# V's bias added by VectorE instead of a matmul, and the second tiles' low probabilities on GpSimd

### What is the reference?

```python
def proj(W, bias):
    y = jnp.tanh(states @ W + bias)
    return y.reshape(b, s, h, d).transpose(0, 2, 1, 3)
q, k, v = (proj(Wq, bq), proj(Wk, bk), proj(Wv, bv))
alpha = jnp.einsum('bhqd,bhkd->bhqk', q, k) / jnp.sqrt(jnp.float32(d))
alpha = jax.nn.softmax(jnp.where(causal, alpha, jnp.finfo(jnp.float32).min), axis=-1)
ctx = jnp.einsum('bhqk,bhkd->bhqd', alpha, v).transpose(0, 2, 1, 3).reshape(b, s, h * d)
x = _layernorm(x + jnp.tanh(ctx @ Wo + bo))
...
x = _layernorm(x + experts(x))
```

### What does the change do?

V's bias was split in two rows and added by a matmul with a matrix of ones, ahead of the three products of every V unit. Now the bias is loaded into all 128 rows, VectorE adds it while it copies the unit from PSUM to SBUF, and ScalarE's tanh reads that copy. In the other part, the low part of the second tiles' probabilities (512 columns) is computed on GpSimd, behind the mask and the root of that group. Contexts wait for both engines. In the groups' order VectorE's addition stands ahead of its low probabilities.

```diff
@@ -314,7 +313,7 @@
                     at = n * HD + h * HALF
                     sp.dma_start(stage[:, at:at + HALF], w[:, h * HALF:(h + 1) * HALF]).then_inc(wqkv_loaded[n][h], 16)
                     if h == 0 and n == 1:
-                        sp.dma_start(bv_row[:], bv.rearrange("(o n) -> o n", o=1)).then_inc(bv_loaded, 16)
+                        sp.dma_start(bv_all[:], bv.partition_broadcast(P)).then_inc(bv_loaded, 16)
             sp.dma_start(stage[:, 3 * HD:4 * HD].rearrange("p (c d) -> p c d", c=C),
                          Wo.rearrange("(c p) d -> p c d", p=P)).then_inc(wout_loaded, 16)
             sp.dma_start(x_all[:, BLOCK_TILES:, :], x_tiles[:, BLOCK_TILES:, :]).then_inc(x_loaded[1], 16)
...
@@ -404,6 +400,13 @@
                     v = probs[:, par, start:end].rearrange("p (n q) -> p n q", q=step)[:, :, 0:P]
                     pool.affine_select(out=v, in_=v, compare_op=ALU.is_ge, fill=0.0, base=0,
                                        pattern=[[0, 4], [1, P]], channel_multiplier=-1).then_inc(probs_masked, 1)
+
+            def low_probs(g):
+
+                cols = slice(2 * BLOCK, 3 * BLOCK)
+                pool.wait_ge(p_hi_ready, 2 * g + 2)
+                pool.tensor_tensor(p_lo[:, g % 2, cols], probs[:, g % 2, cols], p_hi[:, g % 2, cols],
+                                   ALU.subtract).then_inc(probs_ready[1], 1)
 
             def root(b, inner):
...
@@ -426,6 +429,7 @@
                     root(s - 1, 0)
                 if s >= 1 and i == 5:
                     root(s - 1, 1)
+                low_probs(k)
                 if s >= 2 and 1 <= i <= 4:
                     scatter(s - 2, i - 1)
             for t in range(BLOCK_TILES):
...
@@ -455,10 +459,9 @@
 
             def tanh_v(m):
 
-                b, n = work("v", m)
-                act.wait_ge(work_filled[b], n)
+                act.wait_ge(v_summed, m + 1)
                 wait(act, v_split, m - 1)
-                act.activation(v32[:, m % 2, :], ps_work[:, b, :], ACT.Tanh).then_inc(work_drained[b], 1)
+                act.activation(v32[:, m % 2, :], v_sum[:, m % 2, :], ACT.Tanh).then_inc(v_done, 1)
 
             def exp_scores(g):
...
@@ -609,12 +612,15 @@
                                   w_hi[n][:, h * HALF:(h + 1) * HALF],
                                   ALU.subtract).then_inc((wq_split, wk_split, wv_split)[n], 1)
 
-            def split_bv(h):
-
-                cols = slice(h * HALF, (h + 1) * HALF)
-                link(dve.tensor_copy(bv_parts[0:1, cols], bv_row[:, cols]))
-                dve.tensor_tensor(bv_parts[32:33, cols], bv_row[:, cols], bv_parts[0:1, cols],
-                                  ALU.subtract).then_inc(bv_split, 1)
+            def add_bv(m):
+
+                b, n = work("v", m)
+                half = slice(m % 8 // 4 * HALF, (m % 8 // 4 + 1) * HALF)
+                dve.wait_ge(work_filled[b], n)
+                dve.tensor_tensor(v_sum[:, m % 2, :], ps_work[:, b, :], bv_all[:, half],
+                                  ALU.add).then_inc(work_drained[b], 1)
+                dve.wait_ge(work_drained[b], n)
+                dve.sem_inc(v_summed, 1)
 
             def split_xT(blk, src, cols):
...
@@ -643,18 +649,17 @@
                 dve.tensor_tensor(ctxn[:, g % 2].rearrange("p t h d -> p h t d"), c[:, :, :, 0:DH],
                                   rden[:].broadcast_to([P, 2, BLOCK_TILES, DH]), ALU.mult).then_inc(ctx_normed, 1)
 
-            def low_probs(g, part):
-
-                cols = (slice(0, 2 * BLOCK), slice(2 * BLOCK, 3 * BLOCK))[part]
-                dve.wait_ge(p_hi_ready, 2 * g + part + 1)
+            def low_probs(g):
+
+                cols = slice(0, 2 * BLOCK)
+                dve.wait_ge(p_hi_ready, 2 * g + 1)
                 dve.tensor_tensor(p_lo[:, g % 2, cols], probs[:, g % 2, cols], p_hi[:, g % 2, cols],
-                                  ALU.subtract).then_inc(probs_ready, 1)
+                                  ALU.subtract).then_inc(probs_ready[0], 1)
 
             def split_v(m):
 
-                b, n = work("v", m)
                 t, heads = m % 4, slice(m % 8 // 4 * C, (m % 8 // 4 + 1) * C)
-                dve.wait_ge(work_drained[b], n)
+                dve.wait_ge(v_done, m + 1)
                 src, hi = v32[:, m % 2, :].rearrange("p (h d) -> p h d", d=DH), v_hi[:, t, heads, 0:DH]
                 link(dve.tensor_scalar(hi, src, VALUE_FACTOR, None, ALU.mult))
                 dve.scalar_tensor_tensor(out=v_lo[:, t, heads, :], in0=src, scalar=VALUE_FACTOR, in1=hi,
...
@@ -790,11 +795,10 @@
             split_first_xT()
             low_weights(0, 0)
             low_weights(1, 0)
-            dve.wait_ge(bv_cleared, 1)
+            low_weights(2, 0)
             dve.wait_ge(bv_loaded, 16)
-            split_bv(0)
-            low_weights(2, 0)
-            split_bv(1)
+            for m in value_units(-1):
+                add_bv(m)
             for m in value_units(-1):
                 split_v(m)
             low_weights(2, 1)
...
@@ -823,8 +827,10 @@
                     drain_beside(k)
                 if k >= 2:
                     low_ctx(k - 2)
-                low_probs(k, 0)
-                low_probs(k, 1)
+                for m in value_units(k):
+                    if m < GROUPS:
+                        add_bv(m)
+                low_probs(k)
                 for m in value_units(k):
                     if m < GROUPS:
                         split_v(m)
...
@@ -992,16 +998,12 @@
                 blk, t, half = m // 8, m % 4, m % 8 // 4
                 if m in (0, 4):
                     pe.wait_ge(wv_split, 1 + half)
-                    pe.wait_ge(bv_split, 1 + half)
-                if m == 0:
-                    pe.wait_ge(consts_ready, 2)
                 if m % 8 == 0:
                     pe.wait_ge(xT_split, 2 * (blk + 1))
                 b = fill_work("v", m)
                 toks, cols = slice(t * P, (t + 1) * P), slice(half * 512, (half + 1) * 512)
-                pe.matmul(ps_work[:, b, :], ones_rows[:], bv_parts[:, cols], start=True, stop=False)
                 product3(ps_work[:, b, :], (xT_hi[:, blk % 2, toks], xT_lo[:, blk % 2, toks]),
-                         (w_hi[2][:, cols], w_lo[2][:, cols]), start=False).then_inc(work_filled[b], 1)
+                         (w_hi[2][:, cols], w_lo[2][:, cols])).then_inc(work_filled[b], 1)
 
             def scores(g):
...
@@ -1033,9 +1035,12 @@
             def contexts(g):
 
                 pair, par = g % 8, g % 2
+                if g == 0:
+                    pe.wait_ge(consts_ready, 2)
                 if pair % 4 == 0:
                     pe.wait_ge(v_split, g // 4 * 4 + 4)
-                pe.wait_ge(probs_ready, 2 * (g + 1))
+                pe.wait_ge(probs_ready[0], g + 1)
+                pe.wait_ge(probs_ready[1], g + 1)
                 wait(pe, beside_drained, slots_before[g + 1])
                 wait(pe, ctx_normed, g)
                 for bb in range(2):
```

More of the change, by code:

```diff
@@ L111, in attention_moe @@
         ones = sb("ones", [P, P], BF16)
-        ones_rows = sb("ones_rows", [P, P], F32R)
         region = sb("region", [P, E])
@@ L120, in attention_moe @@
         small = sb("small", [P, P])
-        bv_parts = sb("bv_parts", [P, HD], F32R)
+        bv_all = sb("bv_all", [P, HD])
+        v_sum = sb("v_sum", [P, 2, 512])
         b2_all = sb("b2_all", [P, E, D])
@@ L141, in attention_moe @@
         aT = sb("aT", [P, BLOCK])
-        bv_row = sb("bv_row", [1, HD])
         y = sb("y", [P, BLOCK_TILES, D])
@@ L215, in attention_moe @@
         bv_loaded = sem("bv_loaded")
-        bv_cleared = sem("bv_cleared")
         small_loaded = sem("small_loaded")
@@ L224, in attention_moe @@
         wv_split = sem("wv_split")
-        bv_split = sem("bv_split")
+        v_summed = sem("v_summed")
         wout_split = sem("wout_split")
@@ L235, in attention_moe @@
         p_hi_ready = sem("p_hi_ready")
-        probs_ready = sem("probs_ready")
+        probs_ready = [sem(f"probs_ready{n}") for n in range(2)]
         v_split = sem("v_split")
+        v_done = sem("v_done")
         ctx_ready = sem("ctx_ready")
@@ L375, in _ @@
                                pattern=[[-1, P]], channel_multiplier=1).then_inc(ident_ready, 1)
-            pool.memset(bv_parts[:].bitcast(F32), 0.0).then_inc(bv_cleared, 1)
             link(pool.memset(fill[:], 0.0))
@@ L396, in _ @@
             link(pool.memset(eps[:], EPS))
-            link(pool.memset(ones_rows[:].bitcast(F32), 1.0))
             pool.nop().then_inc(consts_ready, 1)
```

### What does the profiler show before the change?

How to read it: one execution, slowest core, us unless ns; L and a number is a source line. 1 busy time by engine, 2 the same in 40 slices (tenths; PEclk the granted TensorE clock), 3 DMA queues, 4 the chain that set the end, 5 groups by cost and what they waited for, 6 DMA issues and landing times.

```text
span 323.5 us, 7469 instructions
## 1 busy us (share of the span) xinstructions
PE 281.4 (87%) x2798; PEld 235.4 (73%) x2798; DVE 234.1 (72%) x654; ACT 228.3 (71%) x430; POOL 97.0 (30%) x136
## 2 busy tenths in 40 slices
PE   7789899999999999989999999987787209999970
PEld 6568678888888878868777887766566209999970
DVE  0869976677879896877988787775736614899981
ACT  3499877888888787878878779874354205988860
POOL 5022211311134221152523115224033310355453
PEclk9999999999999999999999999998978557999995
DMA  6669999940000000000000000000000034566610
GB/s 201 193 174 354 296 267 272 274 97 0 2 2 2 0 2 3 1 19 10 8 2 2 1 2 27 0 11 2 0 18 19 17 129 151 172 204 203 207 38 1
DMA packets 31719, 27.37 MB, mean 85 GB/s; under 512 B 1771, under 2 KB 25270, under 8 KB 31684
## 3 DMA queue, kind: packets, MB, share of 16 engines
q1 hardware_dynamic: 30306, 24.72, 27.7%
q0 software_dynamic: 1248, 2.14, 2.0%
q10 hardware_dynamic: 130, 0.04, 0.1%
HBM read 9.46 MB, written 11.78 MB: 66 GB/s over the span
## 4 chain that ended last, share of the span: by engine, by line
PE 52%; DVE 18%; ACT 12%; issue 7%; POOL 5%; DMA 3%; SPq 2%; POOLq 0%; DVEq 0%; ACTq 0%
PE ps_scores L1227 6%; DVE p_lo L650 6%; PE ps_scores L1020 5%; PE ps_work L967 4%; ACT p_hi L475 4%; PE ps_work L962 4%; PE ps_work L968 3%; PE ps_scores L1014 3%; PE ps_work L969 3%; PE ps_scores L1238 3%; ACT probs L468 3%; PE ps_proj L1238 3%; PE ps_ctx L1049 2%; DMA slots<-pay,slot_i 2%; PE ps_ctx L1051 2%
## 5 line engine op out<-in xcount | busy, mean ns | idle before, releaser
L405 POOL TENSOR_SCALAR_AFFINE_SELECT probs<-probs 128x512 f32<-128x512 f32 x64 | 44.4, 716 | 113.8 <-ACT probs L468 113.7
L650 DVE TENSOR_TENSOR p_lo<-probs,p_hi 128x1024 f16<-128x1024 f32 x64 | 58.7, 959 | 9.8 <-ACT p_hi L475 9.7
L468 ACT ACTIVATE probs<-ps_scores,log_factor 128x1024 f32<-128x1024 f32 x64 | 54.2, 900 | 14.4 <-PE ps_scores L1014 14.3
L475 ACT CAST p_hi<-probs 128x1024 f16<-128x1024 f32 x64 | 50.2, 837 | 5.8 <-POOL probs L405 5.8
L1020 PE MATMUL ps_scores<-w2T 64*128 64x256 f32 x256 | 50.2, 389 | 0.0
L1049 PEld LDWEIGHTS ps_ctx<-v_hi,p_hi 128*128 128x128 f16 x384 | 34.9, 98 | 14.5 <-DVE p_lo L650 7.0
L1014 PEld LDWEIGHTS ps_scores<-w2T 64*128 64x128 f32 x256 | 35.5, 186 | 13.2 <-issue 11.7
L1049 PE MATMUL ps_ctx<-v_hi,p_hi 128*128 128x65 f16 x384 | 38.9, 196 | 5.1 <-DVE p_lo L650 4.0
L453 ACT ACTIVATE w2T<-ps_work,small 128x512 f32<-128x512 f32 x64 | 40.8, 696 | 2.9 <-PE ps_work L969 2.8
L1014 PE MATMUL ps_scores<-w2T 64*128 64x128 f32 x256 | 42.0, 284 | 0.0
L573 ACT ACTIVATE w2n<-ps_scores,w1n 128x128 f32<-128x128 f32 x92 | 26.3, 368 | 22.3 <-PE ps_scores L1227 21.9
(11 more groups left out here) (179 smaller groups left out, 660.1 us busy)
## 6 DMA issues: line engine op xcount, KB each, us to landing
slots<-fill SPq DMA_DIRECT2D x4, 2244.0 KB, 21.4
w1n<-wb SPq DMA_DIRECT2D x23, 259.0 KB
w2n<-in_L_ffn_w_dram SPq DMA_DIRECT2D x1, 2048.0 KB, 15.1
w2n<-slots SPq DMA_DIRECT2D x23, 66.0 KB, 2.0
x_all<-in_L_attn_states_dram SPq DMA_DIRECT2D x1, 768.0 KB, 9.1
wb<-in_L_attn_Wq_dram SPq DMA_DIRECT2D x2, 256.0 KB, 4.4
wb<-in_L_attn_Wk_dram SPq DMA_DIRECT2D x2, 256.0 KB, 4.7
wb<-in_L_attn_Wv_dram SPq DMA_DIRECT2D x2, 256.0 KB, 5.1
```

The source lines that it names most:

```text
L405: pool.affine_select(out=v, in_=v, compare_op=ALU.is_ge, fill=0.0, base=0, pattern=[[0, 4], [1, P]], channel_multiplier=-1).then_inc(probs ...
L468: act.activation(probs[:, g % 2, cols], ps[:, cols], ACT.Exp, scale=DH ** -0.5, bias=log_factor[:]).then_inc(exp_done, 1)
L475: act.copy(p_hi[:, g % 2, cols], probs[:, g % 2, cols]).then_inc(p_hi_ready, 1)
L650: dve.tensor_tensor(p_lo[:, g % 2, cols], probs[:, g % 2, cols], p_hi[:, g % 2, cols], ALU.subtract).then_inc(probs_ready, 1)
```

### How long did it take before?

| what | before |
|---|---|
| time, median of 3 (lowest to highest) | 326.24 us (326.11 to 328.62) |
| the profiled execution: its time, its span | 325.65 us, 323.5 us |
| busy over the span: TensorE, VectorE, ScalarE, GpSimd | 281.4, 234.1, 228.3, 97.0 us |
| busy in 60 to 120 us: the same four | 60.00, 48.03, 50.73, 15.12 us |
| busy in 120 to 180 us | 58.94, 47.46, 46.87, 18.62 us |
| busy in 180 to 240 us | 52.96, 43.57, 41.62, 16.08 us |
| TensorE waiting for VectorE's low probabilities, 60 to 240 us | 3.5 us, 3 times |

### What did the forecast say?

TensorE was taken to set the pace in the middle of the attention stage: 326.2 us, less 6 us of saved bias matmuls, plus 10.9 us of holds, gave 331.1 us; predicted 331 us, 326 to 337 in 8 cases of 10.

### Faster or slower?

The kernel now needs 8.1% more time.

| | before | after |
|---|---|---|
| median (lowest to highest) | 327.03 us (326.11 to 328.62) | 353.69 us (352.76 to 355.11) |
| span of the profiled execution | 323.5 us | 351.1 us |

The ratio is 1.0815, with a 95% interval of 1.0763 to 1.0868: 26.7 us slower, where 4.8 us had been forecast.

What follows compares the result with a forecast made beforehand.

Steps and rivals of the forecast that it cites:

- holds of TensorE: Sixth groups of blocks 1, 2 and 3: contexts wait for GpSimd's subtraction behind the second root; together 10.9 us lost.
- its saving: V units: 32 bias matmuls of 0.23 us leave TensorE, 7.4 us, counted as 6 us gained.
- The first two holds: Groups 13 and 21: GpSimd delivers the low probabilities late, holding contexts by 4.7 and 4.4 us.
- the third: Group 29: a hold of about 3.8 us swallows TensorE's 1.98 us wait one group later, leaving 1.8 us.
- VectorE's load per group stays: Each group: VectorE trades a 0.68 us pass over 512 columns for a bias addition of the same size.
- The start: Kernel start: bias split (1.0 us) goes, two additions before V's tanh and a 512 KB load come; counted as nothing.
- TensorE sets the pace in the middle: Attention stage: TensorE busy all 60.00 us from 60 to 120 us; about a fifth of the stretch not bound by it.
- The strongest counter-case: Whole kernel: later TensorE waits vanish, half of each hold returns, all 7.4 us of matmuls are saved: 324.3 us.

### Why was the prediction wrong?

It gave 331 us (326 to 337), slower; the kernel went from 327.03 to 353.69 us. The direction was right, the size was not: 4.9 us of loss were added up, 10.9 for holds of TensorE less 6 for its saving, and 26.7 us came. Of the 21.8 us between, 3.5 are the holds, 3.5 a scatter that was not foreseen, and 14.7 the bias's part, put at a gain of 6 us where 8.7 us of loss remain with both orders mended.

**The main cause was foreseen, and it is the larger part.** GpSimd works in order, and in the sixth group of blocks 1, 2 and 3 its new subtraction stands behind a root that waits for statistics which VectorE takes late in that group. TensorE's contexts need the subtraction and stood still for 4.80, 5.15 and 3.95 us. With the subtraction put ahead of that root, and nothing else changed, the kernel took 339.31 us: 14.4 of the 26.7 us. I had 10.9 us for it. The first two holds, forecast at 4.7 and 4.4 us, measured 4.80 and 5.15; the 4.7 was partly luck, as it was counted from the end of VectorE's pass (108.07 us) and not from where contexts had begun (108.64 us), which would have given 4.2. For the third I had 1.8 us: 3.8 of hold, less 1.98 for a wait one group later that it would swallow. The hold was 3.95 us and that wait stayed, at 1.73 us; with the order mended it was 2.44 us, so 0.7 us were swallowed. From group 12 to group 31 the order alone cost 13.1 us between the two profiled executions; why the changed kernel also took about 3 us longer from there to its first expert matmul (39.9 against 36.6 us) is not shown. The clock is not the missing part. TensorE's granted clock was 0.52 in the 5 us behind the second hold, and the next group took 8.18 us where it had taken 6.89; but with the subtraction ahead of the root, no hold and the clock at 1.00, it took 8.01 us, of which TensorE was busy for 6.75.

**"VectorE's load per group stays" is the step that failed.** It was counted from the length of two instructions (0.68 us out, 0.68 us in), so that TensorE's 6 us were to be a clean gain, and three things were left out.
- The bias half, with both subtraction passes on VectorE, took 336.88 us, 9.9 us more than before. 8.0 us of it is the addition's load: without the wait for it, an addition of the same size gave 331.64 us and none at all 323.68 us. Almost all of that load was paid after group 11. The pass that moved to GpSimd was to pay for it. It did not: in the changed kernel VectorE was busy for 256.5 us and not 234.1, since operations that read only SBUF grew while GpSimd worked (V's cast from 433 to 853 ns, the 1024-column subtraction from 1.22 to 1.49 us). With the pass moved and V's bias left to its matmul, VectorE was busy for 39.74 of the 50 us from 50 to 100 us, against 35.56 in the kernel before. With the two orders on GpSimd mended the whole change took 335.77 us, about as much as the bias half alone, and VectorE was busy for 35.86 of the 40 us from 140 to 180 us, against 36.15 with the bias half alone: what moving the pass took off VectorE, its longer operations put back on.
- 4.6 us are left for a new wait. ScalarE's tanh of V now waits for VectorE (15.1 us in 19 places in the changed kernel), and the next group's exp stands behind that tanh. I had priced the addition and left out who stands behind it. The many waits cost little each: between the runs with and without the wait, 3.5 us stand at group 2 and only 1.1 us come after it. At the start one wait of 3.22 us, with the bias half alone, stands before an exp that began 3.8 us later than in the kernel before; but 2.9 of the 3.5 us are there at group 0, where three executions of the same instructions scatter by 2.2 us, so the 4.6 us are not shown to be the wait alone.
- The start was put at nothing. With the bias loaded into 128 rows (512 KB) and no addition at all, ScalarE waited 2.2 us for Wv, which it had not done, and contexts of group 2 began 1.1 us later than before, which is within the scatter of single starts.

**"TensorE sets the pace in the middle" held for less than I took.** I counted 6 us for 32 matmuls of 0.23 us. Without them, and with no addition in their place, the kernel gained 2.7 us (323.68 against 326.35), the later start included. From group 2 to group 11 contexts came 2.1 us earlier relative to the kernel before, 0.23 us a group; from there to group 28 0.1 us was gained, at group 31 another 1.1, and TensorE's busy time in 140 to 180 us fell from 39.03 to 37.55 of 40 us. TensorE was busy for 39 of 40 us there, and less work for it still left the time from group 11 to group 28 as it was.

**Not foreseen: the scatter behind the subtraction.** VectorE's layer norm waits until the last scatter has read its rows. With the subtraction in front, the scatter left later, and VectorE stood still for up to 5.1 us (9.3 us in all, 1.9 before, 4.4 with the bias half alone). Putting those scatters ahead as well gave 3.5 us more, 335.77 us.

So the 26.7 us are 14.4 us of order at the root, 3.5 us of order at the scatter, and 8.7 us that remain with both mended; the bias half alone, at 9.9 us, is enough to account for these. How much the operations that VectorE and GpSimd slow in each other cost in the changed kernel is not shown by a run of its own: with GpSimd's subtraction alone and the bias still a matmul (347.11 us) they cost nothing up to group 11, where VectorE had room. The strongest counter-case, that the holds would be half made good later, did not occur: the lag behind the kernel before was larger at groups 14, 22 and 30 than right at the holds (7.5, 16.4 and 25.1 us against 6.6, 15.1 and 24.0).

### What carries over to other kernels?

Work that moves to an engine with little to do joins that engine's order: look at every instruction that stands ahead of it there and at what each waits for, and at everything that now stands behind it. Moving an operation between two others also chains their engines: price the wait of the next engine, and of what stands behind that wait, besides the operation. And before a matmul's length is counted as a gain, ask in which stretch nothing else would then be in the way; here it came in over 9 of 32 groups and, for a last 1.1 us, at the end.

### What did the hardware show?

- GpSimd's subtraction of two 128x512 tiles took 1141 ns at the least and 2244 at the most, VectorE's cast of V 415 to 1400, its 1024-column subtraction 1216 to 2157, the mask 624 to 1612. In the same trace VectorE's operations with an operand in PSUM did not move: the addition of the bias 680 to 692 ns, the normalisation 691 to 693, the split of the context 680 to 693. A cast that takes 0.42 us alone can so cost 1.4 us, more than the time of either operation by itself. One such meeting, in the run with GpSimd's subtraction alone:

```profile
80.16 1.21 DVE L658 TENSOR_TENSOR p_lo<-probs,p_hi 128x1024 f16<-128x1024 f32 x1
80.49 1.90 POOL L412 TENSOR_TENSOR p_lo<-probs,p_hi 128x512 f16<-128x512 f32 x1 [2.78 <-ACT p_hi L483]
81.29 1.39 DVE L667 TENSOR_SCALAR v_hi<-w2T 128x512 f16<-128x512 f32 x1
```

GpSimd's subtraction came second and ended at 82.39 us, 1.0 us after VectorE's pass; the cast behind that pass ended at 82.68 us, 0.3 us after the subtraction. The Trainium skill ("SBUF — State Buffer", "SBUF: two separate sides") says that VectorE and GpSimd share a pair of ports as an exclusive lock: an operation of VectorE with two inputs in SBUF (against one of GpSimd that reads SBUF), or in one of VectorE's two-port modes, and one of GpSimd do not overlap, and the one that starts second waits for the whole instruction of the other. The trace agrees: the pass that came first kept its 1.21 us, and V's cast took 1392 ns in the mean in this run, 423 before.
- On length alone, the Trainium skill ("GPSIMD Engine Reference", 3.1) has GpSimd at about twice VectorE's time for a two-input operation over 2048 fp32 columns; here, over 512, it was 1141 ns against 684, 1.7 times, for the shortest of them.
- TensorE's granted clock fell to 0.52 in the 5 us that followed 5 us with 0.49 us of matmuls, and was back at 1.00 in the next. What this cost was small: the group behind that hold took 8.18 us, and 8.01 us in the run without the hold, at a clock of 1.00.
